# Two-layer graph attention on one core: weighted sums four slots apart, last rows six slots behind, dense second statistics, last group scattered by tile

### Which function is being tuned?

```python
# x: 50000 x 128; src, dst: 12500 edges, sorted by dst; edge_attr: 12500 x 128; edge_type: 12500, 8 kinds
def L0(x, e, src, dst):                      # mean of messages by target node
    msg = ((x @ W_node.T + b_node)[src] + e @ W_edge.T + b_edge) @ W_msg.T + b_msg
    return segment_sum(msg, dst) / maximum(degree, 1)

def rgat_layer(h, src, dst, edge_type, W, q, k, b):
    xw = einsum('nf,rfg->rng', h, W)
    out_j, out_i = xw[edge_type, src], xw[edge_type, dst]
    logits = leaky_relu(out_i @ q + out_j @ k, 0.2)
    alpha = segment_softmax(logits, dst)
    return segment_sum(alpha * out_j, dst) + b

x = layernorm(x + L0(x, edge_attr, src, dst))
h = x
for l in range(2):
    h = relu(rgat_layer(h, src, dst, edge_type, W[l], q[l], k[l], bias[l]))
return layernorm(x + h)
```

### What does the change do?

It changes five things. The slots of the late weighted sums become 74, 78, 82, 86, 90, 95, 100 for groups 7 to 13 (before 74, 77, 80, 83, 86, 93, 100). In the second layer the last rows of a group come six slots after its sum instead of four, on VectorE and ScalarE, and the scales seven instead of five; the loop has two slots more. The ten second statistics of a chunk, and the sums after them, stand in one slot (the fourth of a group) instead of two, and ScalarE's root of them in the fifth slot instead of the sixth. In the last group each normalised tile counts the semaphore by itself, and each scatter waits for its own tile.

```diff
@@ slots
     for g in range(HA, NG):
-        SUMS.append(max(SUMS[-1] + 3, STORE[1] + 5, (g + 1) * (R - 1) + 2))
+        SUMS.append(max(SUMS[-1] + 4, STORE[1] + 5, (g + 1) * (R - 1) + (4 if g < NG - 1 else 2)))
-    SLOTS_ALL = SUMS[-1] + 8
+    SLOTS_ALL = SUMS[-1] + 10
@@ GpSimd
                 for t in range(g * G, g * G + G):
+                    if g == NG - 1:
+                        pool.wait_ge(f_rows[2], t - g * G + NG)
                     nc.gpsimd.indirect_dma_start(
@@ ScalarE
-            def norm_rows(buf, g, h, o, done):
+            def norm_rows(buf, g, h, o, done, each=False):
                 for t in range(G):
                     ins = a.activation(buf[:, g * G + t, :], buf[:, g * G + t, :], ACT.Identity,
                                        bias=nm[:, h, o + t:o + t + 1], scale=rs[:, h, o + t:o + t + 1])
-                ins.then_inc(done, 1)
+                    if each or t == G - 1:
+                        ins.then_inc(done, 1)
...
-                    norm_rows(xd, g, g % 2, XD, f_rows[2])
+                    norm_rows(xd, g, g % 2, XD, f_rows[2], each=g == NG - 1)
...
-                    if k < K_E[j] and r == 6:
+                    if k < K_E[j] and r == 5:
                         act.wait_ge(b_sum, k + 1)
                         root(k, 0, 2 * BR).then_inc(b_sd, 1)
...
-                        if j == 1 and SUMS[s] + 4 == n:
+                        if j == 1 and SUMS[s] + 6 == n:
                             last_norm(s)
@@ VectorE
                 elif n == 3:
                     bulk_shift(k)
-                elif n in (4, 5):
-                    bulk_second(k, range((n - 4) * BR // 2, (n - 3) * BR // 2))
-                    if n == 5:
-                        bulk_sums(k)
+                elif n == 4:
+                    bulk_second(k)
+                    bulk_sums(k)
                 elif n == 7:
                     bulk_scales(k)
...
-                        if j == 1 and SUMS[s] + 4 == n:
+                        if j == 1 and SUMS[s] + 6 == n:
                             last_rows(s)
-                        if j == 1 and SUMS[s] + 5 == n:
+                        if j == 1 and SUMS[s] + 7 == n:
                             last_scales(s)
```

### What does the profiler show before the change?

The page is one execution under the profiler, slowest core; times in us unless marked ns, Lnnn a source line. Parts: engine busy times, 40 slices in busy tenths (PEclk is TensorE's granted clock), DMA queues, the critical chain, the costliest instruction groups (busy, mean ns, idle before and its releaser), DMA issues.

```text
span 1006.1 us, 10944 instructions
## 1 busy us (share of the span) xinstructions
PE 699.3 (70%) x2896; PEld 442.9 (44%) x2896; DVE 815.6 (81%) x2176; ACT 613.3 (61%) x1396; POOL 577.4 (57%) x506
## 2 busy tenths in 40 slices
PE   3546566657553798988977878289799867667840
PEld 3435455445443454555644545255455433333320
DVE  3589999988998869789889995868878878789850
ACT  1659999879998465555856675556446553434421
POOL 4767777777721788787000000387878606768773
PEclk9658777777875799999989999589999987789875
DMA  7276766765542232236325445322232411142210
GB/s 217 82 225 193 218 188 200 207 205 165 178 152 91 89 98 65 86 101 208 112 90 161 139 140 162 90 93 66 67 96 83 160 40 37 52 123 67 84 36 23
DMA packets 87742, 122.99 MB, mean 122 GB/s; under 512 B 14175, under 2 KB 66827, under 8 KB 87680
## 3 DMA queue, kind: packets, MB, share of 16 engines
q1 hardware_dynamic: 69455, 99.35, 31.4%
q0 software_dynamic: 15680, 21.55, 7.8%
q10 hardware_dynamic: 2544, 1.38, 0.6%
HBM read 87.79 MB, written 45.04 MB: 132 GB/s over the span
## 4 chain that ended last, share of the span: by engine, by line
DVE 34%; ACT 16%; PE 14%; POOL 14%; issue 12%; DMA 9%; SPq 1%; POOLq 0%; DVEq 0%; ACTq 0%
POOL xs L456 11%; ACT stage L786 8%; PE ps_y L705 7%; DVE ys L1108 6%; DVE work L1282 4%; DVE st L1057 3%; DVE st L1089 3%; ACT xd L802 3%; DVE ys L1255 3%; DMA stage<-in_x 2%; DVE stage L1051 2%; ACT ys L751 2%; POOL xd L456 2%; DVE opT L1282 2%; DMA out<-stage 2%
## 5 line engine op out<-in xcount | busy, mean ns | idle before, releaser
L786 ACT ACTIVATE stage<-stage,nm,rs 128x128 f32<-128x128 f32 x800 | 319.5, 483 | 11.5 <-DVE nm L1042 10.8
L705 PE MATMUL ps_y<-work,wr 128*128 128x512 f32 (+1 forms) x528 | 241.9, 590 | 59.6 <-DVE work L1282 59.3
L456 POOL DMA_INDIRECT xs<-h_table,posI x98 | 126.5, 1290 | 196.3 <-DMA h_table<-ys 166.8
L705 PEld LDWEIGHTS ps_y<-work,wr 128*128 128x128 f32 x528 | 101.0, 206 | 170.1 <-DVE work L1282 85.6
L456 POOL DMA_INDIRECT xs<-x_table,posI x98 | 125.9, 1284 | 65.1 <-DMA x_table<-xd 35.5
L523 POOL DMA_INDIRECT out<-xd,outI x98 | 117.8, 1202 | 78.6 <-DMA out<-stage 36.1
L1282 DVE SCALAR_TENSOR_TENSOR work<-typB,xs 128x896 f32<-128x896 uint8 x132 | 142.7, 1085 | 15.2 <-PE ps_y L705 7.1
L705 PE MATMUL ps_y<-opT,wr 128*128 128x512 f32 (+1 forms) x256 | 118.8, 590 | 22.7 <-DVE opT L1282 22.7
L456 POOL DMA_INDIRECT xs<-in_x,srcI x98 | 101.1, 1031 | 47.5 <-issue 27.7
L456 POOL DMA_INDIRECT xd<-in_x,dstG x98 | 104.4, 1065 | 30.1 <-issue 28.6
L1047 DVE BATCH_NORM_STATS2 st<-stage 128x6 f32<-128x128 f32 x400 | 82.9, 278 | 30.4 <-DMA stage<-in_x 30.1
(11 more groups left out here) (206 smaller groups left out, 1161.3 us busy)
## 6 DMA issues: line engine op xcount, KB each, us to landing
stage<-in_x SPq DMA_DIRECT2D x39, 640.0 KB, 4.2
out<-stage SPq DMA_DIRECT2D x39, 640.0 KB, 3.1
xs<-alpha_rows SPq DMA_DIRECT2D x28, 448.0 KB, 4.8
x_table<-xd SPq DMA_DIRECT2D x14, 448.0 KB, 3.1
h_table<-ys SPq DMA_DIRECT2D x14, 448.0 KB, 4.4
work<-in_src SPq DMA_DIRECT2D x13, 448.0 KB
ys<-in_edge_attr SPq DMA_DIRECT2D x6, 896.0 KB, 8.6
sameB<-same_rows SPq DMA_DIRECT2D x42, 112.0 KB, 3.3
```

Source lines behind the costliest of these rows:

```text
L456: nc.gpsimd.indirect_dma_start(out=buf[:, t, :], out_offset=None, in_=table, in_offset=bass.IndirectOffsetOnAxis(ap=idx[:, t:t + 1], axis= ...
L705: mm = pe.matmul(ps_y[:, u, lo:hi], wr[:, r, :], rows, start=(r == 0), stop=(r == R - 1))
L786: ins = a.activation(slot(c)[:, r, :], slot(c)[:, r, :], ACT.Identity, bias=nm[:, h, n:n + 1], scale=rs[:, h, n:n + 1])
```

### How long did it take before?

| | |
|---|---|
| time, median of 3 | 1012.64 us (1012.32 to 1015.95) |
| profiled execution: its time, its span | 1007.88 us, 1006.1 us |
| mean granted TensorE clock | 0.84 |
| VectorE busy | 815.6 us (81%) |
| TensorE matmul busy | 699.3 us (70%) |
| ScalarE busy | 613.3 us (61%) |
| GpSimd busy | 577.4 us (57%) |

### What was predicted before the run?

VectorE was taken to bound the slots in both layers, so only its idle time counts. Gains of 7 us (second layer) and 3 (first), less 2.5 at the end, gave 7.5 of 1012.6: 1005 us, 8 in 10 between 996 and 1014.

### What happened to the run time?

The kernel now needs 1.7% less time.

| | before | changed |
|---|---|---|
| time, median (range) | 1014.30 us (1012.32 to 1016.90) | 997.19 us (996.56 to 999.19) |
| profiled execution: time, span | 1007.88, 1006.1 us | 996.91, 995.1 us |
| ratio of times | | 0.9834, 95% interval 0.9803 to 0.9864 |

The kernel is 1.7% faster. By the medians that is 17 us; the two profiled executions are only 11 us apart, because the profiled one of before was shorter than all timed ones of before.

A forecast was written before the change was run, and what follows sets the result against it.

The forecast's parts named there:

- What sets the time: Both layers: VectorE bounds the slots, TensorE mostly waits for masks; only VectorE's idle stretches count, not moved work.
- The main cause: Second layer: two slots more hide 13 us of VectorE's waits for turned rows, half returning as TensorE waits; about 7 gained.
- The first layer: First layer: sums and root a slot earlier remove most of VectorE's 7.3 us wait for ScalarE's roots; 3 us gained.
- The end: After the last weighted sum: group 12's queued scatters cost 6 us, the last sum starts earlier; net 2.5 us lost.
- The scatter by tile: Last group's scatters: worth about 2.4 us otherwise, but hidden behind GpSimd's queue.
- the 3.7 us for an earlier last copy: The end: group 12's normalisation no longer precedes the last copy, so the last weighted sum starts about 3.7 us earlier.

### Why was the prediction right in direction and too small?

The forecast was 1005 us with a range of 996 to 1014; the kernel took 997.19 us, near the low edge, a gain of 17.1 us for a forecast 7.5.

**What sets the time: right.** The prediction took VectorE's idle time between masks as the only time to be won. Between the second layer's first and last weighted sum the kernel lost 23.0 us, and VectorE's time without work there fell by 18.7 us. The other 4.4 us are mostly group 12's last rows, which moved behind the last sum and have to be done there.

**The main cause: the right mechanism, mis-sized.** Moving the last rows from four to six slots behind the sum lets VectorE and ScalarE work on while TensorE turns a group's rows back (transposes them). With this shift alone the kernel of before took 996.0 us, ratio 0.9825 (0.9786 to 0.9863); with the shift undone and the rest of the change kept it took 1021.6 us, ratio 1.005 (1.0018 to 1.0081). So the shift is the whole gain. The traces say the same. From the second layer's first weighted sum to the end of the kernel:

| kernel | us |
|---|---|
| before | 218.5 |
| before, with the shift alone | 201.0 |
| changed | 201.6 |
| changed, shift undone | 227.4 |
| changed, statistics and root put back | 200.1 |
| changed, group 12 alone with its rows four slots behind | 200.3 |

The prediction saw 13 us of waits for turned rows and expected half of them to come back as waits for TensorE's products, as VectorE can run only three slots ahead; that left 7 us (half of 13 is 6.5). That is the failed step. None came back so: VectorE's waits for products fell as well, from 2.8 to 1.6 us. TensorE had time to spare (it waited 47 us for masks before and 43 us after), and its granted clock between the first and the last sum rose from 0.87 to 0.96. What did come back is 3 us of waits for the roots of the last rows on ScalarE (1.1 us before, 4.1 us after), which the prediction didn't name. All 16.0 us of waits for turned rows went, and not 13: the change itself put group 12's rows in front of the last group's.

**A wait left out of the sum.** VectorE also stood 4.3 us for the softmax's exponentials, because ScalarE was held in front of a group's normalisation one slot earlier. The shift removed that too; it is present in both kernels with the rows four slots behind and absent in all with six.

**The spacing of the sums: not priced, and no help by itself.** With sums four apart and the rows still four behind, VectorE needs the turned rows before the next sum and not after it; its waits for them were 28.1 us instead of 16.0. The spacing isn't needed for the gain: the shift alone had it with sums three apart.

**The first layer: no gain for the forecast 3 us.** The earlier root cut VectorE's wait for it (7.3 to 2.5 us from 425 to 660 us), but the layer, from its first gather to its last weighted sum, got no shorter: 308.5 and 312.4 us with its old form, 308.0 to 312.0 us with the new. With statistics and root put back, the kernel took 995.1 us, which can't be told from 997.2. The step took a wait that disappears for time that is won. This miss and the second layer's point opposite ways, so the total was nearer than its terms.

**The end: the sizes held, one reason didn't.** The forecast said that group 12's scatters would start 11 us after the last sum and the last group's 20 us after it, 6 us later than before. They started 11.1 and 20.0 us after it, and the last scatter came 6.1 us later after the sum. The scatter by tile is indeed hidden: the last group's first scatter began 8.5 us after the start of its normalisation. The term that was wrong is the 3.7 us for an earlier last copy (and 3.7 from 6 leaves 2.3 us, not 2.5). The last sum still waits 3.67 us for ScalarE's copy of the last products. Before, these were ready at about 968.5 us and copied at 972.39, behind a normalisation. Now they are ready at about 954.1 us and copied at 955.34, behind group 11's normalisation (952.63 to 955.4 us), so that costs about 1.2 us and the rest of the wait is for the products themselves. What made the sum earlier by a like amount, 4.2 us, is that group 12's rows (965.51 to 969.66 us before) moved behind it. With those rows put ahead of the sum again the kernel took 991.1 us, 6.1 us less, but only 1.4 us of the difference between the traces lie in the part that the edit touches.

**Left open.** The two profiled spans differ by 11.0 us and the medians by 17.1. From the second layer's first sum on the traces differ by 16.9 us; ahead of it the changed kernel's is 5.9 us longer. That part took 787.6 to 796.9 us in six traces, and the shortest is in the trace of before, whose execution was shorter than all thirteen others timed of that kernel. Up to the first layer's first gather both kernels with the late sums three apart took 321.2 us and all four with them four apart 324.6 to 325.6 us, though the edits are all to later work. The cause of that is open.

### What carries over to other kernels?

When an engine in order consumes what another produces a few slots later, price the idle time at the consumer and look for slack at the producer before halving it: if the producer mostly waits too, as here, all of it can be won. Shifting a consumer and respacing its producer are one decision: write down which of two works in the same slot comes first, as the wrong order turned 16 us of waits into 28. What is moved out of the way near the end has to be finished behind the last step, and there the queue of the engine that issues the stores can decide.

### What did the runs show of the hardware?

- At the end of the changed kernel an indirect scatter of 128 rows takes GpSimd 1.28 us from one issue to the next (0.97 busy and 0.30 between), so a group of seven costs 8.9 us, and two groups ready at once leave one after the other. Single scatters kept it busy for up to 2.8 us. In the Trainium skill, "DMA: Bandwidth & Descriptors", section "Specifications", the first-byte latency of the GpSimd path is given as about 1 us; no run here shows it, as the 0.97 us are GpSimd's busy time and another quantity.
- In this kernel less idle time at VectorE went with a higher granted TensorE clock: 0.85 between the second layer's first and last sum with the shift undone (195.9 us), 0.87 before, 0.90 with the shift alone, 0.96 in the changed kernel. TensorE's busy time for the same 380 matmuls was 135.6, 130.5, 126.6 and 118.6 us. How much of the gain came back by this way wasn't separated.
- Executions of the same stretch of code differ: from the first layer's first gather to its first weighted sum 143.8 us in the profiled execution of before and 144.8 in that with the shift alone, 143.7 to 147.6 us in the three with the changed first layer.
